# Row maxima of an attention layer turned on VectorE and placed by GpSimd, in place of TensorE transposes and ScalarE copies

**Trace summary.** The page is one execution under the profiler, slowest core; times in us unless marked ns, Lnnn a source line. Parts: engine busy times, 40 slices in busy tenths (PEclk is TensorE's granted clock), DMA queues, the critical chain, the costliest instruction groups (busy, mean ns, idle before and its releaser), DMA issues.

```text
span 94.6 us, 2081 instructions; the slowest of 8 cores (93.2 to 94.6 us)
## 1 busy us (share of the span) xinstructions
PE 86.1 (91%) x736; PEld 58.0 (61%) x736; DVE 71.7 (76%) x156; ACT 66.5 (70%) x128; POOL 25.6 (27%) x58
## 2 busy tenths in 40 slices
PE   4968989999999999999999999999989999999800
PEld 1313836598546556464665468756579999999600
DVE  5128499999999998999988977083167976388990
ACT  5007642248999999999999999999924339876220
POOL 6990820100001040070595301003000715502200
PEclk9999999999999999999999999999999999999985
DMA  1882024444344455969206990000000000000033
GB/s 10 137 328 101 19 66 102 109 111 109 83 102 101 110 118 101 221 207 286 86 0 137 190 183 0 0 0 0 7 0 0 0 0 7 0 0 0 0 111 111
DMA packets 6293, 7.70 MB, mean 81 GB/s; under 512 B 884, under 2 KB 4340, under 8 KB 6284
## 3 DMA queue, kind: packets, MB, share of 16 engines
q1 hardware_dynamic: 3484, 4.95, 19.7%
q0 software_dynamic: 2656, 2.36, 11.6%
q10 hardware_dynamic: 144, 0.26, 2.0%
HBM read 4.59 MB, written 0.52 MB: 54 GB/s over the span
## 4 chain that ended last, share of the span: by engine, by line
PE 74%; DVE 10%; DMA 6%; ACT 5%; issue 2%
PE banks_ps L816 17%; PE banks_ps L801 12%; PE banks_ps L780 11%; PE banks_ps L871 11%; DMA x_in<-xT 6%; PE banks_ps L733 5%; PE banks_ps L788 4%; PE banks_ps L888 3%; PE banks_ps L713 3%; ACT e L524 2%; PE banks_ps L843 2%; PE banks_ps L825 2%; PE banks_ps L746 2%; DVE x_in L699 2%; DVE res L677 2%
## 5 line engine op out<-in xcount | busy, mean ns | idle before, releaser
L613 DVE TENSOR_REDUCE negmax<-banks_ps 128x1 f32<-128x512 f32 x64 | 39.6, 682 | 2.9 <-PE banks_ps L780 2.5
L524 ACT ACTIVATE e<-banks_ps 128x512 f32<-128x512 f32 x64 | 33.5, 615 | 0.5 <-PE banks_ps L801 0.2
L816 PE MATMUL banks_ps<-e,v 128*32 128x256 f32 x256 | 18.0, 387 | 0.0
L801 PEld LDWEIGHTS banks_ps<-qk 50*128 50x128 f32 x128 | 9.8, 185 | 7.3 <-issue 2.7
L801 PE MATMUL banks_ps<-qk 50*128 50x256 f32 x128 | 14.3, 313 | 0.1
L780 PE MATMUL banks_ps<-qk 50*128 50x512 f32 x64 | 13.8, 452 | 0.3 <-ACT qk L501 0.3
L454 POOL TENSOR_TENSOR mparts<-negmax,zeros 128x8 fp32r<-128x8 f32 x8 | 1.6, 203 | 35.7 <-DVE negmax L613 35.7
L474 ACT ACTIVATE qk<-banks_ps 2x512 fp32r<-2x512 f32 x16 | 9.4, 589 | 1.6 <-PE banks_ps L788 1.2
L816 PEld LDWEIGHTS banks_ps<-e,v 128*32 128x32 f32 x256 | 6.3, 108 | 5.8 <-ACT e L524 1.7
L780 PEld LDWEIGHTS banks_ps<-qk 50*128 50x128 f32 x64 | 6.0, 184 | 4.9 <-issue 1.9
L335 POOL TENSOR_TENSOR hl<-hf,hh 128x512 fp32r<-128x512 f32 x3 | 3.9, 1288 | 13.2 <-ACT hh L474 13.2
(11 more groups left out here) (97 smaller groups left out, 140.3 us busy)
## 6 DMA issues: line engine op xcount, KB each, us to landing
qk<-parts SPq DMA_DIRECT2D x36, 64.0 KB, 2.3
wgT<-wg POOLq DMA_DIRECT2D x2, 384.0 KB, 4.8
wuT<-wu POOLq DMA_DIRECT2D x2, 384.0 KB, 4.2
wdT<-wd POOLq DMA_DIRECT2D x2, 384.0 KB, 5.3
wvo_in<-wvo SPq DMA_DIRECT2D x2, 256.0 KB, 5.6
xb<-x_tok SPq DMA_DIRECT2D x1, 512.0 KB, 7.4
out<-x_in SPq DMA_DIRECT2D x4, 128.0 KB, 1.8
x_in<-xT ACTq DMA_DIRECT2D x1, 256.0 KB, 5.7
```

The costliest lines, as they stand in the source:

```text
L524: nc.scalar.activation(flat(e[:, a % RING, 2 * b:2 * b + 2, :]), home("scores", a, b), ACT.Exp, scale=DH ** -0.5).then_inc(exp_done, 1)
L613: nc.vector.tensor_reduce(negmax[:, u % 2, t, j:j + 1], home("maxima", n), AX.X, ALU.max, negate=True).then_inc(rm_free, 1)
L801: last = mm(home("scores", a, b)[:, j * TH:(j + 1) * TH], ks[rows_of(b, KM), 2 * quad + j, kt * P:(kt + 1) * P], qs[rows_of(b, KM), 2 * qu ...
L816: last = mm(home("products", u)[VC * j:VC * (j + 1), 0:TH], v1[:, kt, 4 * quad + j, :], e[:, a % RING, j, :], start=(kt == 0), stop=(kt == ...
```

**Starting point.**

| what | value |
|---|---|
| time, three runs | 97.41, 98.49, 98.16 us, median 98.16 |
| the profiled execution | 96.74 us; span of its slowest core 94.6 us, of all cores 93.2 to 94.6 |
| granted TensorE clock, mean of the core | 0.98 |
| busy in the span: TensorE, VectorE, ScalarE, GpSimd | 86.1, 71.7, 66.5, 25.6 us |
| busy in 20 to 30 us: TensorE, VectorE, ScalarE | 10.0, 9.99, 9.38 us |
| busy in 30 to 40 us | 10.0, 9.30, 9.81 us |
| busy in 40 to 50 us | 10.0, 9.37, 9.88 us |
| busy in 50 to 60 us | 10.0, 7.39, 9.74 us |
| busy in 60 to 70 us | 9.63, 4.49, 9.01 us |
| TensorE transposes of maxima (L788) | x32, 4.9 us |
| GpSimd power (L465, 128x1) | x2, 608 ns each |

**Computes.**

```python
def layer(x):                       # x: (8, 512, 256) float32, 16 heads of 16
    q, k, v = x @ Wq.T, x @ Wk.T, x @ Wv.T          # split into heads
    s = einsum('bhtd,bhsd->bhts', q, k) / sqrt(16)
    m = max(s, axis=-1, keepdims=True)
    e = exp(s - m)
    out = (e @ v) / (sum(e, axis=-1) + 1e-8)
    x = layernorm(x + out @ Wo.T + bo)
    h = silu(x @ wg.T / 127) * (x @ wu.T / 127)     # wg, wu: (768, 256) int weights
    return layernorm(x + h @ wd.T / 127)            # over 256 features
```

**Patch.** The split maxima are now written in blocks of 32 columns, of which two hold data. VectorE turns the whole tile of 128x256 in blocks of 32 by 32 (turn_max), which leaves the two rows of each block of 32 queries at the head of each of the four groups of 32 partitions, and GpSimd copies them into the rows of qk (place_max): eight copies a unit, each of 2 partitions by 128 elements, each waiting for the one before. TensorE's transposes and ScalarE's copies of the maxima are gone, and with them one PSUM bank use a unit. The last half's second norm takes its factor from GpSimd's power, as the first half's did, in place of ScalarE's square root and VectorE's reciprocal. All orders and the list of banks are written anew. Of the lists, those of TensorE, VectorE and GpSimd are shown.

```diff
 SLOTS = H // GROUPS
 ROWS = 64
+BLOCK = 32
 MAX_ROWS = 2
 KM = 3 * DH + MAX_ROWS
 RING = 8
 STEPS_U = 4
+MAX_COPIES = GROUPS * P // BLOCK
 STEPS = UNITS * STEPS_U
 WARM = 10
...
@@ -68,59 +70,59 @@
 
 PE_ORDER = order("""
     project-0-0 project-0-1 project-1-0 select-0-0 project-1-1 select-0-1 select-1-0 select-1-1 select-2-0 select-2-1 select-3-0 select-3-1
-    maxima-0 maxima-1 maxima-2 maxima-3 project-2-0 project-2-1 maxima-4 maxima-5 project-3-0 project-3-1 maxima-6 values-2 turn_max-0
-    values-0 values-1 maxima-7 scores-0 values-3 scores-1 maxima-8 maxima-9 turn_max-1 maxima-10 scores-2 products-0 products-1 scores-3
-    maxima-11 products-2 scores-4 maxima-12 products-3 scores-5 maxima-13 turn_max-2 turn_o-0 scores-6 maxima-14 products-4 products-5
-    maxima-15 scores-7 products-6 scores-8 maxima-16 products-7 scores-9 scores-10 maxima-17 turn_o-1 turn_max-3 products-8 maxima-18
-    scores-11 maxima-19 products-9 products-10 scores-12 maxima-20 products-11 scores-13 scores-14 maxima-21 turn_o-2 turn_max-4 products-12
-    maxima-22 maxima-23 scores-15 products-13 products-14 scores-16 maxima-24 products-15 scores-17 maxima-25 scores-18 products-16 turn_o-3
-    turn_max-5 maxima-26 maxima-27 scores-19 products-17 products-18 scores-20 scores-21 maxima-28 products-19 maxima-29 scores-22
-    products-20 scores-23 maxima-30 turn_att-0-0 turn_max-6 turn_o-4 products-21 products-22 products-23 maxima-31 scores-24 scores-25
-    scores-26 turn_o-5 out_proj-0-0 turn_att-0-1 turn_att-1-0 turn_max-7 out_proj-0-1 scores-27 products-24 products-25 scores-28 scores-29
-    scores-30 products-26 products-27 scores-31 out_proj-1-0 turn_x1-0-0 turn_x1-0-1 products-28 products-29 products-30 products-31
-    turn_o-6 turn_o-7 gate-0-0 turn_att-1-1 up-0-0 out_proj-1-1 gate-0-2 down-0-0-0 up-0-1 down-0-0-1 up-0-2 turn_x1-1-0 turn_x1-1-1
-    gate-0-1 gate-1-0 gate-1-1 up-1-1 down-0-1-0 up-1-0 down-0-1-1 gate-1-2 down-0-2-0 down-0-2-1 up-1-2 down-1-0-0 down-1-0-1 down-1-1-0
-    down-1-1-1 down-1-2-0 down-1-2-1 down-1-2-2 down-1-2-3
+    maxima-0 maxima-1 maxima-2 project-2-0 project-2-1 maxima-3 maxima-4 maxima-5 project-3-0 project-3-1 maxima-6 values-2 values-3
+    values-0 values-1 maxima-7 maxima-8 scores-0 scores-1 scores-2 maxima-9 scores-3 products-0 products-1 maxima-10 maxima-11 products-2
+    products-3 maxima-12 scores-4 turn_o-0 scores-5 scores-6 scores-7 maxima-13 products-4 products-5 maxima-14 maxima-15 products-6
+    products-7 maxima-16 scores-8 scores-9 turn_o-1 maxima-17 products-8 scores-10 scores-11 products-9 maxima-18 products-10 maxima-19
+    maxima-20 products-11 scores-12 maxima-21 turn_o-2 scores-13 scores-14 turn_att-0-0 products-12 products-13 maxima-22 scores-15
+    maxima-23 products-14 maxima-24 products-15 scores-16 scores-17 turn_o-3 out_proj-0-0 maxima-25 scores-18 products-16 products-17
+    maxima-26 scores-19 maxima-27 products-18 scores-20 maxima-28 products-19 scores-21 products-20 maxima-29 scores-22 products-21
+    maxima-30 scores-23 products-22 maxima-31 turn_o-4 products-23 scores-24 scores-25 scores-26 turn_o-5 turn_att-1-0 products-24
+    turn_att-0-1 scores-27 products-25 products-26 out_proj-0-1 scores-28 scores-29 products-27 scores-30 scores-31 turn_o-6 out_proj-1-0
+    products-28 products-29 turn_x1-0-1 turn_x1-0-0 products-30 products-31 gate-0-0 turn_o-7 gate-0-1 turn_att-1-1 up-0-0 out_proj-1-1
+    gate-0-2 up-0-1 up-0-2 down-0-0-0 down-0-0-1 turn_x1-1-0 turn_x1-1-1 down-0-1-0 down-0-1-1 down-0-2-0 gate-1-0 down-0-2-1 up-1-0 up-1-1
+    gate-1-1 down-1-0-0 gate-1-2 down-1-0-1 up-1-2 down-1-1-0 down-1-1-1 down-1-2-0 down-1-2-1 down-1-2-2 down-1-2-3
 """)
...
 DVE_ORDER = order("""
     x_high-0 x_low-0 x_low-1 w_low-1 low-0 chosen-0 low-1 chosen-2 rowmax-0 rowmax-1 rowmax-2 rowmax-3 rowmax-4 rowmax-5 rowmax-6 rowmax-7
-    low-2 rowmax-8 rowmax-9 rowmax-10 rowmax-11 rowmax-12 rowmax-13 rowmax-14 rowmax-15 low-3 rowmax-16 rowmax-17 rowmax-18 rowmax-19
-    rowmax-20 rowmax-21 rowmax-22 rowmax-23 rowmax-24 rowmax-25 rowmax-26 rowmax-27 rowmax-28 divide-0 rowmax-29 rowmax-30 rowmax-31
-    rowmax-32 rowmax-33 rowmax-34 rowmax-35 divide-1 rowmax-36 rowmax-37 rowmax-38 rowmax-39 rowmax-40 rowmax-41 rowmax-42 rowmax-43
-    divide-2 rowmax-44 rowmax-45 rowmax-46 rowmax-47 rowmax-48 rowmax-49 rowmax-50 rowmax-51 divide-3 rowmax-52 rowmax-53 rowmax-54
-    rowmax-55 rowmax-56 rowmax-57 rowmax-58 rowmax-59 rowmax-60 rowmax-61 divide-4 rowmax-62 rowmax-63 divide-5 add_res-0-0 stats-0-0
-    add_res-0-1 stats-0-1 norm-0-1 norm-0-0 x1_low-0-0 x1_low-0-1 divide-6 divide-7 gated-0-0 hidden-0-0 add_res-1-0 add_res-1-1 stats-1-0
-    stats-1-1 gated-0-2 norm-1-1 norm-1-0 hidden-0-2 x1_low-1-0 x1_low-1-1 gated-0-1 hidden-0-1 hidden-1-1 hidden-1-0 h_low-1-1 h_low-1-0
-    add_out-0-0 add_out-0-1 out_stats-0-0 hidden-1-2-0 hidden-1-2-1 out_stats-0-1 h_low-1-2-0 h_low-1-2-1 out_norm-0-0 out_norm-0-1
-    add_out-1-0 add_out-1-1 out_stats-1-0 out_stats-1-1 out_norm-1-0 out_norm-1-1
+    rowmax-8 rowmax-9 turn_max-0 rowmax-10 rowmax-11 rowmax-12 rowmax-13 low-2 rowmax-14 rowmax-15 rowmax-16 rowmax-17 turn_max-1 low-3
+    rowmax-18 rowmax-19 rowmax-20 rowmax-21 rowmax-22 rowmax-23 rowmax-24 divide-0 turn_max-2 rowmax-25 rowmax-26 rowmax-27 rowmax-28
+    rowmax-29 rowmax-30 rowmax-31 rowmax-32 divide-1 turn_max-3 rowmax-33 rowmax-34 rowmax-35 rowmax-36 rowmax-37 rowmax-38 rowmax-39
+    rowmax-40 divide-2 turn_max-4 rowmax-41 rowmax-42 rowmax-43 rowmax-44 rowmax-45 rowmax-46 rowmax-47 rowmax-48 turn_max-5 rowmax-49
+    divide-3 rowmax-50 rowmax-51 rowmax-52 rowmax-53 rowmax-54 rowmax-55 rowmax-56 turn_max-6 rowmax-57 rowmax-58 rowmax-59 rowmax-60
+    rowmax-61 rowmax-62 rowmax-63 divide-4 turn_max-7 divide-5 add_res-0-0 add_res-0-1 stats-0-1 stats-0-0 divide-6 norm-0-1 norm-0-0
+    x1_low-0-1 x1_low-0-0 divide-7 gated-0-0 gated-0-1 hidden-0-0 add_res-1-0 add_res-1-1 stats-1-0 stats-1-1 hidden-0-1 gated-0-2 norm-1-1
+    norm-1-0 hidden-0-2 x1_low-1-0 x1_low-1-1 add_out-0-0 out_stats-0-0 hidden-1-0 add_out-0-1 out_stats-0-1 h_low-1-0 hidden-1-1
+    out_norm-0-0 out_norm-0-1 h_low-1-1 hidden-1-2-0 hidden-1-2-1 h_low-1-2-0 h_low-1-2-1 add_out-1-0 add_out-1-1 out_stats-1-0
+    out_stats-1-1 out_norm-1-0 out_norm-1-1
 """)
...
 POOL_ORDER = order("""
-    v_ones w_low-2 v_low split_max-0 split_max-1 split_max-2 split_max-3 load_ffn-0 split_max-4 load_ffn-1 load_ffn-2 split_max-5 add_bias-0
-    add_bias-3 add_bias-1 add_bias-2 load_ffn-3 load_ffn-4 split_max-6 load_ffn-5 split_max-7 rstd-0 h_low-0-0 rstd-1 h_low-0-2 h_low-0-1
-    out_rstd-0-0 out_rstd-0-1
+    v_ones w_low-2 v_low split_max-0 place_max-0 split_max-1 place_max-1 split_max-2 place_max-2 split_max-3 place_max-3 load_ffn-0
+    split_max-4 load_ffn-1 place_max-4 load_ffn-2 split_max-5 add_bias-2 place_max-5 load_ffn-4 add_bias-0 split_max-6 load_ffn-5
+    place_max-6 load_ffn-3 split_max-7 add_bias-1 place_max-7 add_bias-3 rstd-0 h_low-0-0 rstd-1 h_low-0-1 h_low-0-2 out_rstd-0-0
+    out_rstd-0-1 out_rstd-1-0 out_rstd-1-1
 """)
...
@@ -191,7 +193,8 @@
         qs, ks = qk[:, :, 0, :], qk[:, :, 1, :]
         v1 = sb("v1", [P, TT, H, VC], F32)
         negmax = sb("negmax", [P, 2, HT, 4], F32)
-        mparts = sb("mparts", [P, 2, HT, 2, GROUPS * ROWS], F32R)
+        mparts = sb("mparts", [P, 2, GROUPS, 2, HT, BLOCK], F32R)
+        mturned = sb("mturned", [P, 2, GROUPS, 2, HT, BLOCK], F32)
         e = sb("e", [P, RING, 4, TH], F32)
         oT = sb("oT", [P, HALVES, QUADS, TH], F32)
         rden = sb("rden", [P, HALVES, HT, H], F32)
@@ -269,6 +270,27 @@
         def home(*holder):
 
             return banks[:, HOMES[holder][0], :]
+
+        def pool_result(event):
+
+            name, args = event[0], event[1:]
+            if name == "w_low":
+                return wqkl_done[1], 1
+            if name == "v_ones":
+                return vone_done, 1
+            if name == "v_low":
+                return wvl_done, 1
+            if name == "split_max":
+                return m_split, args[0] + 1
+            if name == "place_max":
+                return mrow_done, MAX_COPIES * nth(POOL_ORDER, *event)
+            if name == "add_bias":
+                return xb_done, nth(POOL_ORDER, *event)
+            if name == "rstd":
+                return rstd_done, nth(POOL_ORDER, *event)
+            if name == "out_rstd":
+                return orstd_done, nth(POOL_ORDER, *event)
+            return hl_done[args], 1
 
         def wait_home(eng, *holder):
-                eng.wait_ge(mrow_done, max(nth(ACT_ORDER, "copy_max", *args, group) for group in range(GROUPS)))
             elif name == "scores":
                 eng.wait_ge(exp_done, nth(ACT_ORDER, "exp", *args))
...
@@ -445,8 +468,8 @@
                 elif event[0] == "split_max":
                     u = event[1]
                     m = negmax[:, u % 2].rearrange("p t (s g) -> p t s g", s=GROUPS)
```

(103 more changed lines are left out.)

7 lines of the change are left out of this document (removed).

**After the run.** Run time went up by 2.4%.

The changed kernel takes 99.62 us (median of 4 runs, 99.47 to 100.5) against 97.78 us (96.85 to 98.49) for the kernel before: a ratio of 1.0244, 95% interval 1.0164 to 1.0325. It is slower, by about 1.8 us. In the profiled execution the eight cores span 94.6 to 97.9 us, where the kernel before had 93.2 to 94.6.

The account below looks back on a forecast made before the run. VectorE was to set the pace of the attention. Attention up to 0.5 us later, first gate 0.6 us back and tail 0.4 us more were summed as 0.1 to 0.3 us, giving 98.3 us, range 96.2 to 100.6.

Parts of the forecast that it names:

- VectorE sets the pace: Attention: with ScalarE's 9.4 us of copies gone, VectorE's reductions and eight transposes limit; last reduction about 59 us against 58.6.
- the 0.33 us put down: Attention, VectorE: forecast time of one 128x256 transpose in a row of others, 2.7 us for all eight.
- The copies: Last unit of the attention: eight GpSimd copies of maxima, one after another, at 0.35 us each, 2.8 us.
- The end of the attention: End of scores-31: 67.7 us, or 68.2 counted through ScalarE, against 67.7 before; so up to 0.5 us later.
- The gate gives 0.6 us back: Start of the FFN: its first gate, now ahead of the last output transpose (turn_o-7), gives back about 0.6 us.
- The tail: Kernel's end: GpSimd's power after an addition takes about 1.0 us from aggregate to norm, against 0.6; 0.4 us more.

**Why the range held and the sum behind it did not.**

**The outcome and its main cause.** The kernel became slower by 1.8 us (97.78 to 99.62 us). On an undisturbed core (one whose TensorE clock stays full), counted from its first reduction of maxima, the last norm starts 2.1 us later. Two pieces of 0.9 us and one of 0.4 make it up: 0.9 us lie ahead of the first exponential (0.8 of it still there at the last one), 0.9 in the FFN, 0.4 in the tail. They come from the new orders and from the work moved to GpSimd; none was traced to VectorE's transposes. The FFN's piece is shown by experiment: GpSimd's subtraction of 128x512 ran across VectorE's norms of the second half, one norm took 1394 ns instead of 410, and TensorE stood idle for 1.44 us. With that one subtraction held back the last norm came 0.8 us sooner and the FFN's stretch was 22.4 us, as before the change, instead of 23.3; with the norms moved ahead of it the last norm came 1.0 us sooner. The start's piece was moved in part, by 0.6 of 0.9 us. These gains are measured on undisturbed cores: no run brought the kernel's time back clear of its interval (with the norms ahead the ratio to the kernel before was 1.0187, 1.0068 to 1.0305, against 1.0244).

**The range held, its sum missed.** The forecast was 98.3 us with 96.2 to 100.6, and gave faster, same and slower a third each, so that the range held says little; that 99.62 us lay in it is in part luck. The sum behind it was +0.1 to +0.3 us, and the measured difference is six times that or more. The sum was also added up wrongly: its own terms, 0 to 0.5 us for the attention, 0.6 back at the first gate and 0.4 more in the tail, give -0.2 to +0.3. The failed steps are the following.

**VectorE sets the pace: wrong.** The prediction took VectorE as the next limit once ScalarE's 9.4 us of copies were gone, as its reductions had 2.9 us of idle time, and put the last reduction 0.4 us later. The eight transposes cost 437 ns each, not the 0.33 us put down, and still the reductions span 45.0 us in both kernels. With the transposes cut to 202 ns (a part of each tile left unturned) nothing moved, and VectorE waited 1.4 us more for TensorE. So VectorE does not set the pace. That TensorE's list, which is worked off in order, does is read from the waits (VectorE and ScalarE both wait for TensorE) and was not tested: from 22 to 57 us TensorE counts as busy for 34.4 us on an undisturbed core, for 35.0 before with 3.7 us of transposes among them, and relieved of these it did not get through the stretch sooner. Why two different orders give the same span to 0.1 us is open.

**The first exponential: not priced.** The prediction priced GpSimd's placing only at the last unit. The start matters too: the first exponential starts 10.2 us after the first reduction instead of 9.3, and 0.8 us of that are still there at the last exponential. With the first unit's copies shared between ScalarE and GpSimd the start stayed at 10.2; with TensorE's first score steps ordered as before it came at 9.8, right behind GpSimd's last copy; with both at 9.55, where the scores waited for their PSUM banks. So it is the order first, which does all the values' products and one more pair of maxima ahead of the first scores, then GpSimd's chain behind it, then the banks. The copies were sized well: 0.34 us each (2.74 us for eight) against 0.35.

**The end of the attention.** Forecast up to 0.5 us later; it is 0.8 us later, and the reason is the start, not the last unit.

**The gate gives 0.6 us back: it came, and did not last.** The first gate starts 1.7 us after the last exponential instead of 2.6, so 0.9 us came back. At the last down product nothing is left of it. The overlap of norm and subtraction accounts for the 0.9 us by which the stretch from the last exponential to the last down product grew (22.4 to 23.3 us); but with the subtraction held back that stretch is 22.4 us and no shorter than before, with the norms moved ahead 22.2. So most of the earlier gate is lost elsewhere in the new order of the FFN, and where is open. The overlap is the term that the sum left out here: two operations were each priced alone, and what ran beside them was not looked at.

The page "SBUF — State Buffer" of the Trainium skill, section "SBUF: two separate sides", says that VectorE and GpSimd share a pair of SBUF ports as an exclusive lock: when VectorE's operation runs in a mode that uses both pairs of ports, or has two inputs in SBUF, whichever of the two engines starts first holds the pair for its whole instruction and the other blocks. The trace agrees: on all eight cores the norm began 0.02 us after the subtraction and ended 0.15 us behind it, at 3.4 times its own length; reductions that read PSUM stayed at 650 to 693 ns while GpSimd made its 64 copies.

**The tail: right.** 0.4 us more was forecast for GpSimd's power in place of ScalarE's root; from the aggregate's end to the norm 0.95 us pass instead of 0.60, and from the last down product to the last norm 3.0 us instead of 2.6.

**The clock.** The prediction had nothing on it. In the changed kernel's profile two of eight cores fell to a granted clock of 0.50 (1.2 GHz) at 25 to 28 us, and their reductions span 46.5 us instead of 45.0. In the profile of the kernel before no core did. In 4 us from 9 us after the first reduction, about when a fall comes, TensorE was busy for 3.55 us, for all 4 before. With idle products put into its holes (3.86 us busy on six cores, 3.64 on two) no core fell, and over six executions no core's mean clock was below 0.98, in 48 cases, against 6 of 32 in the changed kernel and 8 of 216 in the kernel before; with the first scores reordered (2.70 and 2.76 us busy) six of eight fell. This points to the holes at the first scores as what brings the fall. Whether a given core falls varies: 0 to 4 of 8 in the five kernels that share the changed kernel's start, at 3.53 to 3.55 us busy in all. How much of the 1.8 us it accounts for is not settled, and neither is what late starts account for. In the profiled execution the slowest core (97.9 us) had a late start and no such fall, and the two that fell took 97.6 and 97.7. With the FFN's old orders put back each undisturbed core was 0.4 us faster and the time no shorter (ratio 1.0375, 1.0292 to 1.0458), with three cores fallen.

"TensorE: Matmul & The Clock Gate" of the Trainium skill, section "Part 1: The HAM clock gate", says that the clock is set by how busy TensorE has been recently. The profiles agree in the main: none of eight cores fell at 4.00 and at 3.86 us busy, 0 to 4 at about 3.55, six at 2.70 and 2.76.

**What stays open.** The 0.9 us at the start were moved by 0.35 and 0.6 us, but only in kernels that lost more right behind; a start without either, with banks that suit it, was not tried. The tail's 0.4 us were read from the profiles and not tested alone.
